# Mamba block: z products moved behind softplus, two normalisations moved to GpSimd, an eighth state summed through ScalarE

**Profiler page.** The page is one execution under the profiler, slowest core; times in us unless marked ns, Lnnn a source line. Parts: engine busy times, 40 slices in busy tenths (PEclk is TensorE's granted clock), DMA queues, the critical chain, the costliest instruction groups (busy, mean ns, idle before and its releaser), DMA issues. The chain is left out here.

```text
span 3287.7 us, 51828 instructions
## 1 busy us (share of the span) xinstructions
PE 2951.4 (90%) x17184; PEld 2338.3 (71%) x17184; DVE 2625.3 (80%) x3736; ACT 2035.7 (62%) x3310; POOL 1855.0 (56%) x1941
## 2 busy tenths in 40 slices
PE   5888988898898889889889748999999999999998
PEld 3666666667766666766666636888888888888886
DVE  1998898899899889889988965777777777777765
ACT  5877877787787787778778533444444444444443
POOL 3676667667567666756766522444444444444444
PEclk7999999999999999999999978999999999999999
DMA  1223233323333333322332330000000000000000
GB/s 38 57 65 83 54 71 71 71 65 72 71 65 72 71 65 71 71 65 62 68 78 52 76 116 13 20 20 20 20 20 20 20 20 20 20 20 20 27 14 20
DMA packets 67298, 161.38 MB, mean 49 GB/s; under 512 B 4128, under 2 KB 53536, under 8 KB 54240
## 3 DMA queue, kind: packets, MB, share of 16 engines
q0 software_dynamic: 13824, 100.67, 15.1%
q1 hardware_dynamic: 53216, 57.41, 5.5%
HBM read 40.62 MB, written 16.78 MB: 17 GB/s over the span
## 5 line engine op out<-in xcount | busy, mean ns | idle before, releaser
L634 DVE TENSOR_TENSOR_SCAN stage<-stage,bx_ps 128x512 f32<-128x512 f32 x1024 | 1227.4, 1209 | 165.5 <-PE ht_ps L674 100.2
L674 PE MATMUL ht_ps<-ident,stage 128*128 128x128 f32 x4096 | 640.9, 280 | 125.6 <-DVE y_acc L620 96.9
L1112 POOL TENSOR_TENSOR stage<-stage 128x512 f32<-128x512 f32 x256 | 335.9, 1312 | 731.8 <-DVE stage L1386 441.8
L674 PEld LDWEIGHTS bx_ps<-ident,stage 128*128 128x128 f32 x4096 | 492.3, 144 | 344.5 <-issue 172.7
L363 POOL TENSOR_SCALAR stage<-u_t,bc 128x512 f32<-128x512 f32 x1024 | 707.7, 792 | 49.8 <-PE bx_ps L674 38.0
L674 PE MATMUL bx_ps<-ident,stage 128*128 128x128 f32 x4096 | 641.0, 280 | 89.2 <-POOL stage L363 87.6
L497 ACT ACTIVATE stage<-delta,a_neg 128x512 f32<-128x512 f32 x1024 | 696.6, 718 | 24.1 <-DVE stage L634 23.5
L674 PEld LDWEIGHTS ht_ps<-ident,stage 128*128 128x128 f32 x4096 | 479.5, 144 | 177.8 <-DVE stage L634 131.5
L1392 DVE TENSOR_TENSOR f_a_parts<-stage,f_a_parts 128x512 fp32r<-128x512 f32 x256 | 245.9, 961 | 222.7 <-ACT f_a_parts L1193 222.6
L515 ACT ACTIVATE part<-ht_ps,bc 128x512 f32<-128x512 f32 x384 | 261.5, 681 | 183.4 <-PE ht_ps L674 178.5
L620 DVE SCALAR_TENSOR_TENSOR y_acc<-ht_ps,bc,y_acc 128x512 f32<-128x512 f32 x512 | 371.2, 725 | 1.2 <-PE ht_ps L674 1.0
(11 more groups left out here) (158 smaller groups left out, 4584.2 us busy)
## 6 DMA issues: line engine op xcount, KB each, us to landing
part_sum<-part POOLq DMA_DIRECT2D x96, 1024.0 KB, 7.0
stage<-x_between SPq DMA_DIRECT2D x32, 512.0 KB, 4.4
xs<-in_x SPq DMA_DIRECT2D x16, 512.0 KB, 3.8
xr<-in_x SPq DMA_DIRECT2D x16, 512.0 KB, 3.9
x_between<-xr SPq DMA_DIRECT2D x16, 512.0 KB, 2.9
out<-stage SPq DMA_DIRECT2D x16, 512.0 KB, 2.9
w_in<-in_w_in SPq DMA_DIRECT2D x1, 1024.0 KB, 5.9
stage<-in_w_gate SPq DMA_DIRECT2D x1, 1024.0 KB, 5.1
```

The lines of the kernel that those rows point to most:

```text
L634: nc.vector.tensor_tensor_scan(h[:, n % 2, i], da[:, n % 2, i], bx_ps[i][:, :], 0.0, ALU.mult, ALU.add).then_inc(scan_done, 1)
L674: last = nc.tensor.transpose(out[:, i * P:(i + 1) * P], b, ident[:, :])
L1112: nc.gpsimd.tensor_tensor(aw[:, k], a[:, k], rw_all[:, par, k], ALU.mult).then_inc(aw_step, 1)
```

**Old kernel.**

| | us | share of the span |
|---|---|---|
| profiled execution, device time | 3289.55 | |
| its span | 3287.7 | |
| TensorE busy | 2951.4 | 90% |
| VectorE busy | 2625.3 | 80% |
| ScalarE busy | 2035.7 | 62% |
| GpSimd busy | 1855.0 | 56% |

**Reference program.**

```python
xn = layernorm(x)
xc, z = split(xn @ W_in.T)
xc = silu(causal_conv(xc, taps=4) + conv_b)
delta, B, C = split(xc @ W_x.T)                 # 64, 16, 16
delta = softplus(delta @ W_dt.T + b_dt)
h[t] = exp(delta * A) * h[t-1] + delta * B * xc  # for each of the 16 states n
y = sum_n h[n] * C[n] + Dp * xc
x = x + layernorm((y * silu(z)) @ W_out.T)
```

**Change tried.**

- ScalarE sums eight of the sixteen states instead of seven, at other positions, and there are seven adding transfers in a sequence instead of six; the last is now issued in the next sequence.
- Both normalisations (subtract the mean, multiply by 1/std, 4 tiles of 128x256 each) run on GpSimd instead of VectorE.
- The z half of the input product stands behind softplus (units 49 to 59) instead of between the x products; its Silu is done in the next preparation together with that of x.
- The other pieces are placed anew; x products, output products, delta and u come earlier, the transposes of the input four units later.

```diff
--- before.py
+++ after.py
@@ -29,11 +29,11 @@
 ER, FC = E * R, FF // P
 EPS = 1e-5
 
-SHARED = ((0, 1, 4, 7, 9, 11, 13), (0, 1, 4, 7, 9, 11, 13), (0, 1, 4, 7, 9, 11, 13), (0, 1, 4, 7, 9, 11, 13))
+SHARED = ((0, 1, 3, 6, 7, 9, 12, 14), (0, 1, 3, 6, 7, 9, 12, 14), (0, 1, 3, 6, 7, 9, 12, 14), (0, 1, 3, 6, 7, 9, 12, 14))
 TURNS = len(SHARED[0])
 DIRECT = 1
 LATER = tuple(k for k in range(TURNS) if k != DIRECT)
-SUM_AT = (3, 6, 9, 11, 13, 15)
+SUM_AT = (4, 6, 9, 10, 12, 15, 16)
 LAG = 1
 YS, PS, SUMS = DC * (NS - TURNS), DC * TURNS, len(LATER)
 LORA_SCALE = 2.0
@@ -170,6 +170,7 @@
         conv_step = sem("conv_step")
         z_raw_ready = sem("z_raw_ready")
         xc_ready = sem("xc_ready")
+        zs_ready = sem("zs_ready")
         dtr_done = sem("dtr_done")
         bc_done = sem("bc_done")
         dt_raw_ready = sem("dt_raw_ready")
@@ -219,32 +220,30 @@
 
         PIECES = UNITS + 2
 
-        XN_FLIP = (0, 1)
+        XN_FLIP = (4, 5)
         ACC_FLIP = (6, 7, 8, 9)
-        X_IN, Z_IN = ((11, 15, 18, 25), (21, 30, 32, 34))
-        OUT = (20, 24, 28, 36, 37, 39, 40, 42)
-        DT_IN = (43, 44, 45, 46)
-        DT = (47, 50, 53, 54)
-        BC_IN = (50, 51, 53, 54)
-        U_FLIP = (55, 57, 59, 61)
-
-        XN_COPY, IN_COPY = ((3, 4), 1)
-        SILU, DT_COPY, BC_COPY = (38, 45, 54)
-        SOFTPLUS = (48, 51, 53, 54)
-        U_COPY = (54, 57, 59, 61)
-        O_COPY = (37, 44)
-        RSTD, RSTD2 = (37, 61)
-
-        GATE = (9, 10, 13, 15)
-        CONV = ((18, 19, 21), (22, 23, 24), (25, 26, 27), (30, 31, 32))
+        X_IN, Z_IN = ((10, 13, 16, 20), (49, 52, 56, 58))
+        OUT = (16, 19, 22, 23, 25, 26, 27, 28)
+        DT_IN = (30, 31, 32, 34)
+        DT = (36, 39, 42, 45)
+        BC_IN = (37, 39, 40, 42)
+        U_FLIP = (45, 48, 51, 54)
+
+        XN_COPY, IN_COPY = ((4, 5), 1)
+        SILU, DT_COPY, BC_COPY = (28, 35, 43)
+        SOFTPLUS = (37, 40, 43, 46)
+        U_COPY = (45, 48, 50, 54)
+        O_COPY = (22, 29)
+        RSTD, RSTD2 = (48, 40)
+
+        GATE = (11, 12, 13, 15)
+        CONV = ((16, 17, 18), (19, 20, 21), (22, 23, 24), (26, 27, 28))
 
         Y1 = (6, 7, 8, 9)
-        DELTA = (49, 53, 56, 58)
-        STATS, NORM = ((30, 31, 32, 33), (39, 41, 42, 44))
-        STATS2 = (42, 44, 49, 50)
-        NORM2 = (1, 2, 3, 4)
-
-        IN_ORDER = sorted(X_IN + Z_IN)
+        DELTA = (44, 46, 49, 52)
+        STATS, NORM = ((30, 33, 35, 37), (53, 55, 57, 62))
+        STATS2 = (27, 28, 31, 35)
+        NORM2 = (5, 6, 7, 8)
 
         def behind(m, q):
 
@@ -257,14 +256,13 @@
                 return part_ready, PS * m + on_act(n, i) + 1
             return y_done, YS * m + on_dve(n, i) + 1
 
-        def in_bank(s, at):
-
-            return IN_ORDER.index(at) % 2 if isinstance(s, int) and s == 0 else 0
-
-        def in_before(s, at, which):
-
-            turns = 2 if isinstance(s, int) and s == 0 else 1
-            return sum(a in which for a in IN_ORDER[:max(0, IN_ORDER.index(at) - turns + 1)])
+        def x_bank(s, c):
+
+            return c % 2 if s == 0 else 0
+
+        def x_taken(s, c):
+
+            return DC * s + max(0, c - 1 if s == 0 else c)
 
         block = ctx.enter_context(nc.Block())
 
@@ -325,15 +323,28 @@
                     pool.wait_ge(delta_ready, DC * s + c + 1)
                     nc.gpsimd.tensor_tensor(u[:, c], delta[:, par, c], xc[:, par, c], ALU.mult).then_inc(u_ready, 1)
 
+            def norm(s, q):
+                if q in NORM:
+                    j = NORM.index(q)
+                    pool.wait_ge(rstd_done, s + 1)
+                    nc.gpsimd.tensor_scalar(xs[:, j], xs[:, j], mv[:, j, 0:1], rstd[:, j:j + 1],
+                                            ALU.subtract, ALU.mult).then_inc(xn_done, 1)
+
             def tail(s, par, q):
                 if q in GATE:
                     c = GATE.index(q)
                     pool.wait_ge(u_tp, DC * up_to(s + 2))
                     pool.wait_ge(y1_done, DC * s + c + 1)
+                    pool.wait_ge(zs_ready, s + 1)
                     nc.gpsimd.tensor_tensor(g[:, c], y1[:, c], zs[:, par, c], ALU.mult).then_inc(g_done, 1)
 
 
             def residual(s, q):
+                if q in NORM2:
+                    j = NORM2.index(q)
+                    pool.wait_ge(rstd2_done, s + 1)
+                    nc.gpsimd.tensor_scalar(o[:, j], o[:, j], mv2[:, j, 0:1], rstd2[:, j:j + 1],
+                                            ALU.subtract, ALU.mult).then_inc(yn_done, 1)
                 if q == 8:
                     pool.wait_ge(yn_done, TT * (s + 1))
                     pool.wait_ge(xr_loaded, 16 * (s + 1))
@@ -369,6 +380,8 @@
                             prep(m + 1, 1 - par, q)
                         if edge not in (0, 1):
                             residual(m - 2, q)
+                        if ahead:
+                            norm(m + 2, q)
                     add_parts(m, n)
                     if n == 0 and not first:
                         add_parts(m - 1, NS)
@@ -381,16 +394,26 @@
                                     base=0, pattern=[[-1, P]], channel_multiplier=1).then_inc(ident_ready, 1)
             pool.wait_ge(loaded, ALL_LOADED)
             for q in range(PIECES):
+                norm(0, q)
+            for q in range(PIECES):
                 prep(0, 0, q)
+            for q in range(PIECES):
+                norm(1, q)
             over_tiles(SEQS, main)
             add_parts(SEQS - 1, NS)
-            residual(SEQS - 2, 8)
+            for q in range(DC * NS):
+                residual(SEQS - 2, q)
             for q in range(PIECES):
                 tail(SEQS - 1, 1, q)
-            residual(SEQS - 1, 8)
+            for q in range(DC * NS):
+                residual(SEQS - 1, q)
 
         @block.scalar
         def _(act):
+            def gate_silu(s, par):
+                act.wait_ge(z_raw_ready, DC * (s + 1))
+                nc.scalar.activation(zs[:, par], zs[:, par], ACT.Silu).then_inc(zs_ready, 1)
+
             def norm(s, q):
                 if q == RSTD:
 
@@ -416,21 +439,21 @@
                             act.wait_ge(conv_step, (TAPS - 1) * (DC * s + c - 1))
                         act.wait_ge(xin_done, DC * s + c + 1)
                         for k in range(TAPS - 1):
-                            nc.scalar.activation(tap[:, c % 2, k], side[:, in_bank(s, X_IN[c])], ACT.Copy, scale=conv_w[:, c, k:k + 1])\
+                            nc.scalar.activation(tap[:, c % 2, k], side[:, x_bank(s, c)], ACT.Copy, scale=conv_w[:, c, k:k + 1])\
                                 .then_inc(tap_step, 1)
-                        nc.scalar.activation(xc[:, par, c], side[:, in_bank(s, X_IN[c])], ACT.Identity, bias=conv_b[:, c:c + 1],
+                        nc.scalar.activation(xc[:, par, c], side[:, x_bank(s, c)], ACT.Identity, bias=conv_b[:, c:c + 1],
                                              scale=conv_w[:, c, TAPS - 1:TAPS]).then_inc(tap_ready, 1)
                     if q == Z_IN[c] + IN_COPY:
 
                         if begun(DC * (s - 2) + c + 1):
                             act.wait_ge(g_done, DC * (s - 2) + c + 1)
                         act.wait_ge(zin_done, DC * s + c + 1)
-                        nc.scalar.activation(zs[:, par, c], side[:, in_bank(s, Z_IN[c])], ACT.Copy).then_inc(z_raw_ready, 1)
+                        nc.scalar.activation(zs[:, par, c], side[:, 0], ACT.Copy).then_inc(z_raw_ready, 1)
                 if q == SILU:
                     act.wait_ge(conv_step, (TAPS - 1) * DC * (s + 1))
                     nc.scalar.activation(xc[:, par], xc[:, par], ACT.Silu).then_inc(xc_ready, 1)
-                    act.wait_ge(z_raw_ready, DC * (s + 1))
-                    nc.scalar.activation(zs[:, par], zs[:, par], ACT.Silu).then_inc(xc_ready, 1)
+                    if begun(s):
+                        gate_silu(s - 1, 1 - par)
                     nc.scalar.preload_act_table_set("natural_log_exp_and_others")
                 if q == DT_COPY:
                     if begun(DC * s):
@@ -532,6 +555,9 @@
                             tail(m - 1, 1 - par, DC * n + i)
                         if not last:
                             prep(m + 1, 1 - par, DC * n + i)
+                        elif DC * n + i == SILU:
+                            gate_silu(m, par)
+                            nc.scalar.preload_act_table_set("natural_log_exp_and_others")
                         if ahead:
                             norm(m + 2, DC * n + i)
                 if not last:
@@ -573,11 +599,6 @@
                     dve.wait_ge(st_done, TT * s + j + 1)
                     pass_waits(dve, dve_passed)
                     nc.vector.bn_aggr(mv[:, j], stats[:, j]).then_inc(mv_done, 1)
-                if q in NORM:
-                    j = NORM.index(q)
-                    dve.wait_ge(rstd_done, s + 1)
-                    nc.vector.tensor_scalar(xs[:, j], xs[:, j], mv[:, j, 0:1], rstd[:, j:j + 1],
```

(56 more changed lines are left out.)

**Estimate beforehand.** VectorE was taken to set the pace in the Mamba sequences, ahead of TensorE. Per sequence 5.1 + 3 - 3.5 = 4.6 us, over 15 sequences about 70 us: 3286.8 - 70 = 3217 us, range 3183 to 3260.

**After the run.** Change in run time: -2.2%.

The changed kernel takes 3213.43 us (median of 4 runs, 3211.37 to 3214.18) against 3285.98 us: a ratio of 0.9776, 95% interval 0.9759 to 0.9793. It is faster by 72 us, 2.2%. The span of the profiled execution fell from 3287.7 to 3212.4 us, by 75.3 us.

The account below looks back on a forecast made before the run.

Parts of the forecast that it names:

- Eight normalisations are worth 0.32 us each, 2.6 us of a sequence: In each Mamba sequence, eight 128x256 normalisations move from VectorE to GpSimd, each 0.32 us of the pace: 2.6 us gained.
- Four additions to ScalarE are worth 0.64 us each, 2.6 us of a sequence: In each Mamba sequence, four output-sum additions leave VectorE for ScalarE, each occupying VectorE 0.64 us: 2.6 us gained.
- The new places cure the wait at delta, 3 us: Delta stands further behind softplus and u is ready earlier, easing GpSimd's and VectorE's waits: some 3 us of a sequence.
- Crowded TensorE groups and the late last transfer take back 3.5 us: Crowded TensorE product groups and state 14's transfer, issued just ahead of its transposes, together cost 3.5 us of a sequence.
- The feared way to slower: At each sequence start, late transfer and input transposes stall TensorE, then ScalarE, some 7 us: about 3315 us; slower's chance 0.10.

**Why the time came out as forecast, and what was wrong in the sum.**

The forecast was 3217 us, and 3213.43 us was measured (before: 3285.98). The total holds, but in part by luck. The sequences gained 98.7 us where 70 were forecast, and the two ends, which the forecast left out, gave 23.8 us back: the two errors nearly cancel.

**The main cause.** A sequence fell from 116.09 to 109.51 us, 98.7 us over fifteen. Two things made that, and they need each other: the normalisations left VectorE, and the pieces and transfers were placed so that GpSimd stands less in its order for ScalarE, with the next state's products behind it (at delta 5.3 us in 468 us instead of 27.2, at the adding transfers 42.6 instead of 78.9). The shortest proof is the changed kernel with seven states over ScalarE again and each of the old six transfers issued one state later: 3217.32 us, 109.92 us a sequence, with 5.3 us at delta and 5.8 at the transfers. Against the kernel before, VectorE has about 3.1 us less work (105.1 to 102.0) and 3.0 us less idle time (10.9 to 7.9). Taken apart the parts lose: the new places without the moved work took 3374.16 us, the moved work in the old places 3403.94 us. In the new places each part can be priced. Moving the normalisations to GpSimd is worth 5.1 us of a sequence with the new transfer units (114.62 to 109.51) and 4.7 with the old ones (121.19 to 116.49); the transfer units are worth 6.6 (116.49 to 109.92). Without the normalisations' move all the rest of the change gave 1.5 us of a sequence (116.09 to 114.62).

**"Eight normalisations are worth 0.32 us each, 2.6 us of a sequence": too small in the new order.** The work that left VectorE was sized rightly: its busy time fell by 5.2 us of a sequence, 5.1 forecast for the normalisations and the additions together. But with the normalisations back on VectorE in the changed kernel a sequence took 114.62 us, 5.1 more than the 109.51 of the change. VectorE's busy time grew by 6.1 us. Seven of the eight take about 0.40 us; one starts while GpSimd is making eight products in a row and takes 4.44 us, until they end. So some 4 us of the 5.1 are a collision that the new order brings, and that the move to GpSimd takes away again. In the kernel before the longest of the second normalisation's 64 took 0.57 us (of the first's 64, 1.44 us) and the medians were 0.40 us, so the row by which I priced them was right for the old order, and not for the new one.

**"Four additions to ScalarE are worth 0.64 us each, 2.6 us of a sequence": wrong as a gain.** They did leave VectorE. But with seven states, and transfers that fit, the kernel takes 3217.32 us against 3213.43 us, and 109.92 us a sequence against 109.51: 0.4 us, which the spread of the runs (3212.16 to 3217.6 and 3211.37 to 3214.18 us) does not tell from nothing. VectorE's idle time in the kernel with eight is 1.7 us longer. The step counted work taken off the busiest engine as time off the end, while TensorE was at 206.43 of 234 us and is at 215.05 now, above VectorE's 214.11; with seven states it is at 211.97, below VectorE's 217.93. VectorE's waits behind TensorE's transposes are 34.4 us in 468 us with eight states and 28.0 with seven, 1.5 us of a sequence. So the idle time that ate the gain is time behind TensorE; that TensorE's fullness makes it was not tested.

**"The new places cure the wait at delta, 3 us": right in kind.** GpSimd's stand there fell from 27.2 to 5.3 us in 468 us, and VectorE's idle time in states 11 to 15 from 8.1 to 0.9 us of a sequence. The size, 3 us, was too low, and the condition was missed: it needs the new transfer units too. With the old transfers in the new places a sequence took 116.49 us, because GpSimd stood up to 8.84 us at a transfer for ScalarE's fourth copy; one state later gave 109.92 us. In the old places the same shift of the transfers made a sequence 4.5 us longer, as GpSimd then stood 10.24 us at delta instead.

**"Crowded TensorE groups and the late last transfer take back 3.5 us": right in kind, high for the transfer.** VectorE's idle time in states 2 to 5 and 8 to 10 rose from 2.4 to 8.2 us of a sequence, where the crowded groups stand; no run took one of them away. At the start of a sequence (states 0 and 1) it is 0.4 us as before, so the late transfer costs VectorE at most that. The terms for the places (a gain of 3, a loss of 3.5) added up to a loss of 0.5 us; the idle time measured fell by 1.4.

**Not in the sum at all: the two ends, 23.8 us.** The forecast multiplied the steady sequence by 15 and left the prologue and the tail as they were. The first write of `y_acc` came at 106.1 us instead of 94.2, and with the normalisations on VectorE in the same places at 95.2 us (seven states) and 96.7 us (eight), so it is GpSimd's normalisations; the z products are in the 1.0 us from 94.2 to 95.2. GpSimd's timeline in the changed kernel:

```profile
69.99 1.26 POOL L324 TENSOR_TENSOR work_b<-delta,xc 128x512 f32<-128x512 f32 x1
80.72 4.82 POOL L330 TENSOR_SCALAR xs<-xs,mv,rstd 128x256 f32<-128x256 f32 x4 [9.47 <-ACT rstd L423]
85.53 5.36 POOL L374 TENSOR_SCALAR stage<-u_t,bc 128x512 f32<-128x512 f32 x8
```

The second sequence's normalisation stands in front of the first sequence's first products, and waits 9.47 us for a 1/std that ScalarE makes after all of its prologue. The products start at 85.53 us; before they started at 73.49. At the other end the time from the last scan to the span's end grew by 11.9 us. Four normalisations of the last but one sequence take GpSimd 5.09 us and four of the last 4.82 us, in rows of four at the end of the block, where VectorE took 1.38 us each time, and TensorE stands 5.51 us before the last accumulator transposes, which need the seventh transfer:

```profile
1826.50 0.86 POOL L361 DMA_DIRECT2D part_sum<-part  x1 [9.84 <-ACT part L538]
1827.09 5.09 POOL L346 TENSOR_SCALAR o<-o,mv,rstd 128x256 f32<-128x256 f32 x4
...
1834.56 1.09 PE L761 MATMUL side<-ident,y_acc 128*128 128x128 f32 x4 [5.51 <-issue]
```

With seven states, the last of them 13 instead of 14, and the last transfer at the same unit, this end was 4.9 us shorter (1382.6 against 1387.5 us). With eight states and the normalisations on VectorE it was 6.4 us shorter (1381.1). The two make 11.3 of the 11.9 us; with both undone (the new places alone, old transfer units) the end was 10.4 us shorter (1377.1 us). So by the sum: 4.6 us x 15 = 70 was forecast for the sequences and nothing for the ends; 98.7 less 23.8, 75 us, was measured.

**The feared way to slower** (the late transfer and the input transposes make TensorE and then ScalarE stand some 7 us at each start, 3315 us) did not come at that size: TensorE's row for the accumulator transposes has 15.5 + 2.1 us of idle time before it over the whole run, 5.51 us of it in the stand above, behind the last sequence; before the change it had 2.1 us. ScalarE stood up to 4.7 us for the input's transposes, 16.0 us in four starts against 5.0 before, and VectorE's idle time at the start of a sequence did not grow by it.

**What to carry to other kernels.**

Where two engines are nearly as full as each other (here VectorE 91% and TensorE 88% busy), price a move by what taking it back does with the rest of the change in place: here four additions worth 2.6 us on the busiest engine were worth some 0.4 us, and eight normalisations worth 2.6 us were worth 5.1. For an in-order engine that runs ahead of its partners, put each piece that waits for another engine so late that its input is already there, the issue of a transfer too; a wait moved there holds up everything behind it. Later is not better by itself: the same shift of the transfers gained 6.6 us of a sequence in the new order and lost 4.5 in the old one, where GpSimd's next wait took its place. And count prologue and tail by themselves: an operation that is free on a side engine in the steady state stands bare at both ends.

**What the runs showed of the hardware.**

- A VectorE `tensor_scalar` of 128x256 f32 from SBUF to SBUF took 4.44 us instead of 0.40 us when it started in a row of eight GpSimd `tensor_scalar` products, and ended 0.15 us behind the row; it waited for the whole row and not for one product. That happened to 28 of the 118 VectorE normalisations that started inside a GpSimd product, in three kernels that have them on VectorE; 89 took 0.40 to 0.79 us, one 1.44 us. What decides it was not found. Scans and additions with a PSUM operand kept their times beside the same products.
- GpSimd takes 1.21 us from start to start for a subtract and a multiply with two per-partition scalars over 256 columns, and 0.67 us for a product over 512 columns (the means of their records are 1211 to 1434 ns and 780 ns, and overlap in rows). VectorE takes 0.40 us for the former. What makes the form so slow on GpSimd was not tried.
- TensorE's granted clock fell to 0.50, 1.2 of 2.4 GHz, from 1006 to 1018 us, after 6 us in which TensorE was busy for 4.17 us and stood up to 1.83 us for GpSimd's products, in the kernel before with each transfer one state later. In the changed kernel it was 1.00 in each 10 us from 980 to 1100 us, though 0.86 from 848 to 860 and from 956 to 968 us. With the normalisations back on VectorE it was 0.63 and 0.52 in the two stretches of 4 us from 1104 us on, in the first of which TensorE was busy for 0.66 us beside the 4.44 us normalisation.
